# Mixture-of-experts stage by pair of experts: indirect DMA for the tokens, split-precision scatter inside the next group

## The chip, the cores and the metric

The kernel runs on one core of a Trainium2 chip. The metric is the device time of one execution in microseconds, the median of several. Engine names: TensorE (PE), VectorE (DVE), ScalarE (ACT), GpSimd (POOL), SyncE (SP).

## The reference

The input is 32 sequences of 256 tokens of 128 floats. First comes an attention layer with 16 heads between layer norms and a residual. Then, per sequence, a layer norm, a gate over 8 experts, and for each expert the 64 tokens with the highest affinity:

```python
affinity = transpose(softmax(einsum('bsd,ed->bse', x, gate_w)), (0, 2, 1))
gating, idx = top_k(affinity, k)                 # k = 64 of 256 tokens, for 8 experts
x_in = x[bidx, idx]
h = silu(einsum('bekd,eid->beki', x_in, w_gate)) * einsum('bekd,eid->beki', x_in, w_up)
x_e = einsum('beki,edi->bekd', h, w_down)        # inner width 512
out = zeros_like(x).at[bidx, idx].add(gating[..., None] * x_e)
```

The result is normalised again and added to the stage's input. Everything is float32.

## The kernel before

Three blocks follow each other. The attention block pipelines 32 sequences (steps of `run`), stores x1 and its norm xn to two scratch tensors in HBM, and finds the top 64 of the first 16 sequences. A short block (from 580 us) makes the affinities of the other 16 and splits the first expert weights into a high part rounded to fp32r and a low part. The third block, the expert stage, is the one that changes.

It works on 4 groups (NG) of 8 sequences (GB). Each engine has its own program in a fixed order written out by hand, and waits on semaphores; nothing is planned at run time. The prologue handles group 0's tokens, `body(0)` and `body(3)` are written out, and a hardware loop runs `body` for groups 1 and 2.

**Gather.** For a sequence, `pick_rows` (VectorE, L1233 through `one_hot`) writes one-hot rows, slot by token. TensorE transposes them (`transpose_pick`, L1340, eight bf16 transposes), ScalarE copies them out (`copy_pick`, L1162), and `gather` (L1353) multiplies them with the high and low part of the 256 tokens, which SyncE loaded (L1060), ScalarE rounded (L1156) and GpSimd subtracted (`split_lo`, L1100). `gathered_hi` and `gathered_lo` (L1166, L1248) leave the turned tokens of all 8 experts in `xeT_hi`, `xeT_lo`.

**Experts.** A group has 32 units n (NU): expert n // 4, inner tile n % 4, 512 columns (8 sequences of 64 slots). `gate_up` (L1366 to L1368) makes three fp32r products for the gate and three for the up weights, `gated` (L1181) the silu, and L1293 the product `hid`. There are two banks for each, so unit n + 2 waits for the product of unit n. After every 8 units, a pair of experts m, `down(m)` (L1380) is issued two units late. It is float32, 64 columns wide per expert, 128 instructions. `weighted` (L1268) multiplies by the gate values into `xe`.

**Scatter.** `put_rows` (L1233) writes one-hot rows again, `scatter` (L1395) sums the 4 pairs of a sequence in float32, in 16 passes. VectorE takes statistics (L1255, L1262), GpSimd the inverse root (`rstd_of`, L1108 to L1116), ScalarE normalises out of PSUM (`last_norm`, L1174), GpSimd adds x1 (`residual`, L1123), SyncE stores (L1087). Between two groups the scatter of sequence b alternates with the gather of sequence b of the next group.

In group 0 VectorE also does the eight top-k rounds of the late 16 sequences (`LATE_ROUNDS`), and GpSimd splits the weights of experts 2 to 7 (`split_weights`, L932).

Of the kernel before, what the change touches and what calls it, by code (L numbers as in the profile page):

```python
# [77 lines left out]
def build(nc, x, Wq, bq, Wk, bk, Wv, bv, Wo, bo, gamma, beta, gate, wg, wu, wd, pe_tab, out):  # L78
# [18 lines left out]
    with top:  # L97
# [7 lines left out]
        xn_dram = nc.dram_tensor("xn_scratch", (B, P, ST, D), F32, kind="Internal").ap()  # L105
# [9 lines left out]
        slot_gate = sb("slot_gate", [P, B, M])  # L115
        neghalf = sb("neghalf", [P, ST])
# [75 lines left out]
        def slot_copies(dve, done, r, src):  # L192

            for n, dst in enumerate((slot_token, slot_gate)):
                for half in range(2):
                    rows = slice(half * CAP, (half + 1) * CAP)
                    v = src[rows, n].rearrange("p (b m two) -> p b m two", m=M, two=2)
                    dve.tensor_copy(dst[rows, r * RB:(r + 1) * RB], v[:, :, :, half]).then_inc(done, 1)

# [6 lines left out]
        with ExitStack() as actx:  # L206
# [105 lines left out]
            with nc.Block() as block:  # L312
                @block.sync
                def _(sp):
# [5 lines left out]
                    def run(q, c):  # L320
# [49 lines left out]
                def _(pool):  # L370
# [8 lines left out]
                    def zeros():  # L379
# [4 lines left out]
                        pool.iota(iota[:], pattern=[[1, S]], base=0, channel_multiplier=0,  # L384
                                  allow_small_or_imprecise_dtypes=True).then_inc(consts, 1)
# [21 lines left out]
                    def run(q, c):  # L407
# [63 lines left out]
                        if on(q, c, -3):  # L471
                            pool.wait_ge(consts, 7)
# [144 lines left out]
                def _(dve):  # L617
# [68 lines left out]
                    def run(q, c):  # L686
# [3 lines left out]
                        for k in range(16):  # L690
# [63 lines left out]
                            if k == 15 and on(q, c, B):  # L754
                                dve.wait_ge(top_ps, 1)
# [210 lines left out]
        with ExitStack() as ectx:  # L966
# [5 lines left out]
            tok_pick = se("tok_pick", [P, GB, M])  # L972
            tok_put = se("tok_put", [P, GB, M])
            gat = se("gat", [P, GB, M])
            xn_rows = se("xn_rows", [P, NBX, ST, D])
            xn_hi = se("xn_hi", [P, 2, ST, D], F32R)
            xn_lo = se("xn_lo", [P, 2, ST, D], F32R)
            x1_rows = se("x1_rows", [P, NBX, ST, D])
            pick = se("pick", [P, 2, M, S], BF16)
            pickT = se("pickT", [P, 2, ST, M * P], F32R)  # L980
            xeT_hi = se("xeT_hi", [P, E, GB * CAP], F32R)
            xeT_lo = se("xeT_lo", [P, E, GB * CAP], F32R)
            silu = se("silu", [P, 2, GB * CAP])
            NBH = 3
            hid = se("hid", [P, NBH, IT, GB * CAP])

            put = wg_sb[:].rearrange("p e i -> p (e i)").rearrange("p (b m s) -> p b m s", b=NBX, m=M)
            xe = wu_sb[:].rearrange("p e i -> p (e i)").rearrange("p (m b d) -> p m b d", m=M, b=GB)
            est = se("est", [P, 2, ST, 6])
            emv = se("emv", [P, 2, ST, 2])  # L990
            eve = se("eve", [P, ST])
            negm = se("negm", [P, ST])
            ers = se("ers", [P, 2, ST])
            nmr = se("nmr", [P, 2, ST])
            zn = se("zn", [P, 2, ST, D])
            res = se("res", [P, 2, ST, D])
# [4 lines left out]
            ps_p = ps("ps_p", [P, ST, M * P], BF16, ectx)  # L1001
            ps_x = ps("ps_x", [P, ST, D], F32, ectx)


            ps_pt = (ps_p[:], ps_d[:, GB // 2:].rearrange("p b d -> p (b d)").bitcast(BF16).rearrange("p (t n) -> p t n", t=ST))
            ps_f = (ps_x[:], ps_d[:, 0:ST])

            ps_fl = ps_f + tuple(t[:].rearrange("p (t d) -> p t d", t=GB // 2)[:, 0:ST] for t in (ps_g[0], ps_u[0]))

            def sum_bank(b, follows):  # L1010
                return ps_f[b % 2] if follows else ps_fl[b % 4]

            xn_loaded = [sem(f"xn_loaded{n}") for n in range(NBX)]
            x1_loaded = [sem(f"x1_loaded{n}") for n in range(NBX)]
            hi_done, lo_done = sem("hi_done"), sem("lo_done")
# [450 lines left out]
```

## Time and profile before

| | us |
|---|---|
| median of 3 runs | 1026.24 (1025.31 to 1028.86) |
| profiled execution, its own time | 1025.26 |
| its span, first to last instruction | 1023.5 |
| PE, DVE, ACT, POOL busy | 934.0, 725.4, 597.9, 485.3 |
| expert block begins | 586.5 |
| first gate product of groups 0, 1, 2, 3 | 607.0, 712.1, 818.3, 922.1 |
| last down product | 990.3 to 997.5 |

Matmuls overlap in the pipeline, so what one costs is the distance between starts, not its duration. A bracket at the end of a timeline row holds the idle time ahead of the instruction and what ended it.

### The profile page before, as it was taken

Reading aid. Unit: us, or ns where it says so; the run is one execution under the profiler, and the core shown is the slowest. Engines: PE = TensorE matmul, PEld = TensorE weight load, DVE = VectorE, ACT = ScalarE, POOL = GpSimd, SP = SyncE. Lnnn points to the kernel's source line nnn. Section 1 sums busy time; section 2 is a strip of 40 time slices with the busy share of each in tenths; the row PEclk is TensorE's granted clock in tenths of the full one; section 3 lists DMA queues with packets and bytes.
Section 4 is the critical chain, followed back from the end, with each engine's and each line's share of the span. In section 5 each row is a group of like instructions: output and inputs, shape, how many; then the busy total and the mean of one; then the engine's idle time right before and its main releaser. Section 6 shows DMA issues by size and latency. Waiting matters only on the chain. (4 is left out here: it accounts for less than half of the span.)

```text
span 1023.5 us, 27865 instructions
## 1 busy us (share of the span) xinstructions
PE 934.0 (91%) x9758; PEld 625.7 (61%) x9758; DVE 725.4 (71%) x1697; ACT 597.9 (58%) x1068; POOL 485.3 (47%) x1014
## 2 busy tenths in 40 slices
PE   1589999999999999999997389999999899999995
PEld 1245555555555555555543258887888788878885
DVE  5458989898898898898897478548454744484433
ACT  1348888888888888888875284236223633263312
POOL 5525777777777777777644334017000700061006
PEclk9999999999999999999998599999999999999998
DMA  1323332332322322344421120002100210011002
GB/s 44 88 78 100 104 97 74 90 86 73 97 77 77 103 77 77 98 115 124 112 66 48 35 74 1 1 12 63 52 1 12 64 53 1 12 53 43 1 2 62
DMA packets 92952, 62.62 MB, mean 61 GB/s; under 512 B 7744, under 2 KB 90816, under 8 KB 92864
## 3 DMA queue, kind: packets, MB, share of 16 engines
q1 hardware_dynamic: 85040, 54.81, 19.2%
q10 hardware_dynamic: 7824, 6.63, 2.2%
q8 instruction: 56, 0.92, 0.4%
q14 instruction: 32, 0.26, 0.1%
HBM read 23.66 MB, written 12.58 MB: 35 GB/s over the span
## 5 line engine op out<-in xcount | busy, mean ns | idle before, releaser
L683 DVE TENSOR_REDUCE nm<-ps_s 128x4 f32<-128x1024 f32 x256 | 312.4, 1220 | 59.6 <-PE ps_s L806 56.3
L517 ACT ACTIVATE probs<-ps_st 128x1024 f32<-128x1024 f32 x256 | 261.8, 1023 | 24.5 <-PE ps_st L793 22.7
L1181 ACT ACTIVATE silu<-ps_g 128x512 f32<-128x512 f32 x128 | 76.6, 599 | 185.9 <-PE ps_g L1368 185.6
L1293 DVE TENSOR_TENSOR hid<-silu,ps_u 128x512 f32<-128x512 f32 x128 | 87.7, 687 | 129.6 <-PE ps_u L1368 124.9
L821 PE MATMUL ps_av<-probs,vst 128*32 128x256 f32 x2048 | 164.5, 393 | 1.7 <-ACT o_aug L539 1.3
L788 PE MATMUL ps_st<-qks 64*128 64x256 bf16 x1024 | 129.4, 276 | 0.0
L1100 POOL TENSOR_TENSOR xn_lo<-xn_rows,xn_hi 128x256 fp32r<-128x256 f32 x32 | 24.1, 759 | 220.2 <-ACT xn_hi L1156 220.2
L793 PE MATMUL ps_st<-nmT,picker 64*128 64x256 bf16 x1024 | 126.6, 271 | 0.0
L1380 PE MATMUL ps_d<-wd_sb,hid 128*64 128x128 f32 x2048 | 115.3, 273 | 2.2 <-DVE hid L1293 2.2
L1380 PEld LDWEIGHTS ps_d<-wd_sb,hid 128*64 128x64 f32 x2048 | 111.5, 137 | 7.5 <-issue 5.6
L806 PE MATMUL ps_s<-qks 64*128 64x256 bf16 x1024 | 101.8, 278 | 15.2 <-DVE nm L683 13.6
L399 POOL TENSOR_TENSOR rstd<-veps,neghalf 128x2 f32<-128x2 f32 x128 | 90.9, 711 | 5.3
L788 PEld LDWEIGHTS ps_st<-qks 64*128 64x128 bf16 x1024 | 49.6, 93 | 59.0 <-issue 38.9
L821 PEld LDWEIGHTS ps_av<-probs,vst 128*32 128x32 f32 x2048 | 40.7, 108 | 53.3 <-issue 36.9
L806 PEld LDWEIGHTS ps_s<-qks 64*128 64x128 bf16 x1024 | 39.7, 95 | 45.0 <-DVE nm L683 27.2
L393 POOL TENSOR_SCALAR veps<-mv 128x2 f32<-128x2 f32 x128 | 28.2, 221 | 65.2 <-issue 46.0
L1366 PE MATMUL ps_g<-xeT_hi,w_hi 128*128 128x512 f32 x128 | 53.2, 415 | 4.0 <-issue 2.0
L1108 POOL TENSOR_SCALAR eve<-emv 128x2 f32<-128x2 f32 x32 | 10.7, 333 | 93.1 <-DVE emv L1262 88.8
L793 PEld LDWEIGHTS ps_st<-nmT,picker 64*128 64x128 bf16 x1024 | 50.7, 96 | 3.2
L1368 PE MATMUL ps_g<-xeT_hi,w_lo 128*128 128x512 f32 x128 | 50.6, 395 | 0.0
L1367 PE MATMUL ps_u<-xeT_lo,w_hi 128*128 128x512 f32 x128 | 50.6, 395 | 0.0
L1368 PE MATMUL ps_u<-xeT_hi,w_lo 128*128 128x512 f32 x128 | 50.5, 395 | 0.0
(176 smaller groups left out, 1814.8 us busy)
## 6 DMA issues: line engine op xcount, KB each, us to landing
qks<-qk_part SPq DMA_DIRECT2D x192, 128.0 KB, 2.4
x_in<-x SPq DMA_DIRECT2D x32, 128.0 KB, 2.2
x_res<-x SPq DMA_DIRECT2D x32, 128.0 KB, 2.3
x_scratch<-x SPq DMA_DIRECT2D x32, 128.0 KB, 1.9
xn_scratch<-xn SPq DMA_DIRECT2D x32, 128.0 KB, 1.7
xn_rows<-xn_scratch SPq DMA_DIRECT2D x32, 128.0 KB, 2.2
x_rows<-x_scratch SPq DMA_DIRECT2D x32, 128.0 KB, 2.2
out<-res SPq DMA_DIRECT2D x32, 128.0 KB, 1.9
```

Of the source, the lines that this page charges most:

```text
L399: pool.tensor_tensor(out=rstd[n][:], in0=veps[n][:], in1=neghalf[:], op=ALU.pow).then_inc(rstd_done[n], 1)
L517: nc.scalar.activation(probs[:, u % 4], ps_st[u % 2][:], ACT.Exp, scale=SCALE).then_inc(exp_done, 1)
L683: dve.tensor_reduce(out=heads2[:, :, pair:pair + 2], in_=ps_s[:], axis=AX.X, op=ALU.max, negate=True).then_inc(max_done, 1)
L788: nc.tensor.matmul(ps_st[u % 2][:, g], ks[rows, c, i, kt * P:(kt + 1) * P], qs[rows, c, i, :], start=True, stop=False)
L793: last = nc.tensor.matmul(ps_st[u % 2][:, g], picker[rows, i], nmT[rows, c % 2], start=False, stop=True)
L806: last = nc.tensor.matmul(ps_s[:, f, n], qs[rows, cc, pair + n, t * P:(t + 1) * P], ks[rows, cc, pair + n, :], start=True, stop=True)
L821: last = nc.tensor.matmul(ps_av[32 * g:32 * g + 32, f], vst[:, c, kt, HH * f + i], probs[:, u % 4, g], start=(s2 == 0 and kt == 0), stop=( ...
L1181: nc.scalar.activation(silu[:, n % 2], ps_g[n % 2][:], ACT.Silu).then_inc(silu_done, 1)
L1293: dve.tensor_tensor(out=hid[:, e % NBH, it], in0=silu[:, n % 2], in1=ps_u[n % 2][:], op=ALU.mult).then_inc(hid_done, 1)
L1366: nc.tensor.matmul(bank[n % 2][:], hi, xeT_hi[:, e], start=True, stop=False)
L1368: nc.tensor.matmul(bank[n % 2][:], lo, xeT_hi[:, e], start=False, stop=True).then_inc(done, 1)
L1380: last = nc.tensor.matmul(ps_d[half * CAP:(half + 1) * CAP, b], hid[:, (2 * m + half) % NBH, it, b * CAP:(b + 1) * CAP], wd_sb[:, 2 * m + ...
```

## The change

Tokens reach SBUF as rows of the selected slots, one indirect DMA for each sequence and pair of experts, 128 rows of 512 bytes, issued by GpSimd. `slot_row` holds the row numbers. xn is stored in plain token order for that. TensorE turns the 128 rows of four sequences at a time (`turn`), ScalarE rounds the high part out of PSUM, VectorE subtracts it for the low part. One-hot gather rows, their transposes and the gather matmuls are gone. Gathers run up to three pairs ahead, a pair's transposes stand behind units 3 and 5 of the pair before.

The down product of a pair is issued behind unit 2 of the next pair, also across groups. Its weighted result is split into high and low parts (ScalarE, GpSimd), stored side by side, so that a scatter matmul in fp32r has 256 columns; ScalarE copies the low sum out and VectorE adds it to the high one. The scatter of group g stands behind units 6 to 9 and 11 to 14 of group g + 1, its normalisation behind units 11 to 14 and 16 to 19. One put mask of a sequence is one operation. The weight splitting of experts 2 to 7 moves to VectorE; the late rounds move. The loop over groups is written out.

```diff
+        slot_row = sb("slot_row", [P, B, M], U32)
+        batch_row = sb("batch_row", [P, B, M])
@@ slot_copies
+            dve.tensor_tensor(out=slot_row[:, bs], in0=slot_token[:, bs], in1=batch_row[:, bs], op=ALU.add).then_inc(done, 1)
@@ SyncE, attention
-                            sp.dma_start(scratch(xn_dram, b, cc), xn2[:, cc % 2]).then_inc(xn_stored[cc % 2], 16)
+                            sp.dma_start(x_rows(xn_dram, b, cc), xn2[:, cc % 2]).then_inc(xn_stored[cc % 2], 16)
@@ expert block
+            ps_t = ps("ps_t", [P, GB // 2, D], F32, ectx)
+            ps_x = ps("ps_x", [P, ST, 2, D], F32, ectx)
+            LATE_ROUNDS = (8, 9, 10, 11, 14, 16, 17, 18)
+            SCATTER = (6, 7, 8, 9, 11, 12, 13, 14)
+            SUM = tuple(n + 1 for n in SCATTER)
+            NORM = tuple(n + 5 for n in SCATTER)
+            PUT_EARLY, PUT_LATE = 26, 10
@@ GpSimd
+                    def gathers(pp, bs=range(GB)):
+                        g, m = divmod(pp, M)
+                        if pp >= NP:
+                            return
+                        if pp >= 2:
+                            pool.wait_ge(xt_ps, 2 * (pp - 1))
+                        if pp == NP // 2:
+                            pool.wait_ge(late_slots, 5)
+                        for b in bs:
+                            pool.indirect_dma_start(xg[pp % 2][:, b], None, rows, bass.IndirectOffsetOnAxis(slot_row[:, GB * g + b, m:m + 1], 0)
+                                                    ).then_inc(gathered[pp % 2], 16)
+                    def xe_lo(pp, half):
+                        pool.wait_ge(xehi_done, 2 * pp + half + 1)
+                        pool.tensor_tensor(out=xe[:, pp % M, bs, 1], in0=xw[:, half], in1=xe[:, pp % M, bs, 0], op=ALU.subtract
+                                           ).then_inc(xelo_done, 1)
...
+                    for pp in range(3):
+                        gathers(pp)
+                    for g in range(NG):
+                        if g:
+                            for half in range(2):
+                                xe_lo(M * g - 1, half)
+                        gathers(M * g + 3, range(0, 4))
+                        if g:
+                            rows_out(g - 1, range(0, 4))
+                        gathers(M * g + 3, range(4, 8))
+                        xe_lo(M * g, 0)
+                        if g:
+                            for b in (4, 5):
+                                rstd_of(g - 1, b)
+                            residual(g - 1, 4)
+                            rstd_of(g - 1, 6)
+                        xe_lo(M * g, 1)
+                        if g:
+                            residual(g - 1, 5)
+                            rstd_of(g - 1, 7)
+                            for b in (6, 7):
+                                residual(g - 1, b)
+                        for m in range(1, M - 1):
+                            gathers(M * g + 3 + m)
+                            for half in range(2):
+                                xe_lo(M * g + m, half)
+                        gathers(M * g + 3 + M - 1)
@@ ScalarE, per unit n (pp: pair, r: unit in it)
+                            if g and n in SUM:
+                                sum_lo(g - 1, SUM.index(n))
+                            if r == 3 and pp:
+                                xe_hi(pp - 1, 0)
+                                if n // PU != 1:
+                                    xe_hi(pp - 1, 1)
+                            if n == 2 * PU:
+                                xe_hi(M * g, 1)
+                            gated(NU * g + n)
+                            if not g and 2 <= n < E:
+                                first_part(n // 2 * 2, n % 2)
+                            if r in (3, 5) and pp + 1 < NP:
+                                turned_hi(pp + 1, (r - 3) // 2)
+                            if g and n in NORM:
+                                last_norm(g - 1, NORM.index(n))
@@ VectorE, per unit n
+                            if g and n in SUM:
+                                summed(g - 1, SUM.index(n))
+                            if r == 3 and pp:
+                                for half in range(2):
+                                    weighted(pp - 1, half)
...
+                            if g and n in SUM:
+                                last_aggr(g - 1, SUM.index(n))
+                            if r in (4, 6) and pp + 1 < NP:
+                                turned_lo(pp + 1, (r - 4) // 2)
+                            if n == PUT_EARLY:
+                                for b in range(NBX):
+                                    put_rows(g, b)
+                            if g and n == PUT_LATE:
+                                for b in range(NBX, GB):
+                                    put_rows(g - 1, b)
+                            if not g and 2 <= n < E:
+                                split_weights(dve, n // 2 * 2, n % 2)
@@ TensorE
+                    def turn(pp, half):
+                        if not half:
+                            pe.wait_ge(gathered[pp % 2], 16 * GB * (pp // 2 + 1))
+                        if pp or half:
+                            pe.wait_ge(xthi_done, 2 * pp + half)
+                            pe.wait_ge(xtlo_done, 2 * pp + half)
+                        for b in range(GB // 2):
+                            last = nc.tensor.transpose(ps_t[:, b], xg[pp % 2][:, half * GB // 2 + b], ident[:])
+                        last.then_inc(xt_ps, 1)
+                    def scatter(g, b):
+                        k = GB * g + b
+                        pe.wait_ge(put_done, k + 1)
+...
+                        ring = len(last_banks) if g == NG - 1 else 1
+                        if k >= ring:
+                            pe.wait_ge(sum_done, max(k - ring, GB * g - 1 if ring > 1 else 0) + 1)
+                        for t in range(ST):
+                            for m in range(M):
+                                last = nc.tensor.matmul(sum_bank(g, b)[:, t], put[:, b % NBX, m, t * P:(t + 1) * P], xe[:, m, b],
+                                                        start=m == 0, stop=m == M - 1)
...
+                        for n in range(NU):
+                            gate_up(g, n)
+                            if r == 2 and pp:
+                                down(pp - 1)
+                            if r in (3, 5) and pp + 1 < NP:
+                                turn(pp + 1, (r - 3) // 2)
+                            if g and n in SCATTER:
+                                scatter(g - 1, SCATTER.index(n))
+                    down(NP - 1)
+                    for b in range(GB):
+                        scatter(NG - 1, b)
```

## Rows read from the trace of the kernel before

**Rows 1.** Busy time by stretch: span, PE, PEld, DVE, ACT, POOL, PEclk, DMA share, GB/s.
```profile
565.00:590.00 25.00, 8.34 (x38) 5.71 (x38) 12.03 (x43) 7.04 (x16) 10.10 (x20) 0.50 0.13 42
607.00:712.10 105.10, 102.11 (x930) 86.68 (x931) 70.17 (x189) 43.77 (x75) 33.65 (x47) 1.00 0.06 18
...
818.20:922.10 103.90, 101.27 (x929) 86.76 (x929) 56.49 (x141) 38.65 (x71) 21.79 (x46) 1.00 0.10 30
```

**Rows 2.** Timeline of PE in group 1: start, us, engine, line, operation.
```profile
733.83 0.50 PE L1366 MATMUL ps_g<-xeT_hi,w_hi 128*128 128x512 f32 x1
...
745.16 7.21 PE L1380 MATMUL ps_d<-wd_sb,hid 128*64 128x128 f32 x128
752.30 0.49 PE L1366 MATMUL ps_g<-xeT_hi,w_hi 128*128 128x512 f32 x1
```

**Rows 3.** Timeline of PE between groups 2 and 3, one batch of eight.
```profile
895.24 2.00 PE L1395 MATMUL ps_x<-wu_sb,wg_sb 128*128 128x128 f32 x16
897.00 0.71 PE L1353 MATMUL ps_g<-pickT,xn_hi 128*128 128x512 f32 x2
...
898.02 0.62 PE L1340 MATMUL ps_p<-identb,pick 128*128 128x128 bf16 x8
898.48 2.00 PE L1395 MATMUL ps_d<-wu_sb,wg_sb 128*128 128x128 f32 x16
```

**Rows 4.** Timeline of PE in the attention stage, four float32 transposes.
```profile
314.20 0.66 PE L875 MATMUL misc<-ident,o_aug 128*128 128x128 f32 x4
314.79 0.28 PE L788 MATMUL ps_st<-qks 64*128 64x256 bf16 x2
```

**Rows 5.** Timeline at the start of the expert block, SyncE's queue and PE.
```profile
586.54 9.72 SPq L1060 DMA_DIRECT2D xn_rows<-xn_scratch  x8
...
607.00 0.47 PE L1366 MATMUL ps_g<-xeT_hi,w_hi 128*128 128x512 f32 x1 [0.83 <-ACT xeT_hi L1166]
```

**Rows 6.** Groups of instructions from 570 us: count | busy us, mean ns | idle, releasers.
```profile
L1293 DVE TENSOR_TENSOR hid<-silu,ps_u 128x512 f32<-128x512 f32 x128 | 87.7, 687 | 129.6 <-PE ps_u L1368 124.9 <-ACT silu L1181 2.3
L1181 ACT ACTIVATE silu<-ps_g 128x512 f32<-128x512 f32 x128 | 76.6, 599 | 185.9 <-PE ps_g L1368 185.6 <-DVE hid L1293 0.2
...
L1268 DVE TENSOR_TENSOR wu_sb<-ps_d,gat 128x512 f32<-128x512 f32 x32 | 21.9, 686 | 26.6 <-PE ps_d L1380 26.6
...
L1174 ACT ACTIVATE zn<-ps_x,nmr,ers 128x128 f32<-128x128 f32 x28 | 11.3, 453 | 29.3 <-POOL nmr L1116 29.3
...
L1255 DVE BATCH_NORM_STATS2 est<-ps_x 128x6 f32<-128x128 f32 x28 | 6.9, 286 | 10.8 <-PE ps_x L1395 10.7
...
L932 DVE TENSOR_TENSOR w_lo<-wu_sb,w_hi 128x1024 fp32r<-128x1024 f32 x1 | 1.2, 1215 | 0.0
```

**Rows 7.** Groups of instructions of POOL over the whole span, same columns.
```profile
L430 POOL TENSOR_TENSOR qk_rest<-qk,qk_part 128x512 f32<-128x512 f32 x32 | 37.1, 1158 | 23.1 <-ACT qk_part L559 23.0
...
L932 POOL TENSOR_TENSOR w_lo<-wg_sb,w_hi 128x1024 fp32r<-128x1024 f32 x4 | 9.5, 2378 | 12.8 <-ACT w_hi L926 12.8
```

**Rows 8.** A DMA issue on SyncE's queue, and the page's median landing time.
```profile
577.45 0.33 SPq L339 DMA_DIRECT2D xn_scratch<-xn  x1
...
xn_rows<-xn_scratch SPq DMA_DIRECT2D x32, 128.0 KB, 2.2
```

**Rows 9.** Timeline of DVE in group 0: four one-hot rows, twice.
```profile
622.85 4.38 DVE L1233 TENSOR_SCALAR wg_sb<-iota,tok_put 128x256 f32<-128x256 f32 x4
...
641.92 1.13 DVE L1233 TENSOR_SCALAR wg_sb<-iota,tok_put 128x256 f32<-128x256 f32 x4
```

**Rows 10.** Timeline of the end of the span, PE and POOL.
```profile
990.33 7.21 PE L1380 MATMUL ps_d<-wd_sb,hid 128*64 128x128 f32 x128 [0.85 <-DVE hid L1293]
...
1002.36 0.22 POOL L1108 TENSOR_SCALAR eve<-emv 128x2 f32<-128x2 f32 x1 [75.58 <-DVE emv L1262]
...
1015.65 0.22 POOL L1108 TENSOR_SCALAR eve<-emv 128x2 f32<-128x2 f32 x1
...
1017.93 0.22 POOL L1108 TENSOR_SCALAR eve<-emv 128x2 f32<-128x2 f32 x1
```

More of the change, by code:

```diff
@@ L971, in build @@
             NU = E * IT
[L972 to L981, printed above, removed]
@@ L1091, in _, with load_x1 @@
-                    groups(sp, prologue, body)
+                    def load_x1(k):
+                        if k >= 4:
+                            sp.wait_ge(res_done, k - 3)
+                        sp.dma_start(x1_rows[:, k % 4], x1_dram[k]).then_inc(x1_loaded[k % 4], 16)
+                    sp.wait_ge(wl_done, E)
+                    for k in range(4):
+                        load_x1(k)
+                    for k in range(B):
+                        sp.wait_ge(res_done, k + 1)
+                        sp.dma_start(out[k].rearrange("(t p) d -> p t d", p=P), res[:, k % 2]).then_inc(stored[k % 2], 16)
+                        if k + 4 < B:
+                            load_x1(k + 4)
@@ L1131, in body @@
-                    def body(g, follows):
-                        if first(g):
-                            for e in range(2, E, 2):
-                                for which in range(2):
-                                    split_weights(pool, e, which)
-                        if follows:
-                            for b in range(2):
-                                split_lo(g + 1, b)
-                        for b in range(GB):
-                            if follows and b + 2 < GB:
-                                split_lo(g + 1, b + 2)
+                    rows = xn_dram.rearrange("b s d -> (b s) d")
@@ new lines, in residual, with rows_out @@
+                    def residual(g, b):
+                        k = GB * g + b
+                        pool.wait_ge(zn_done, 2 * k + 2)
+                        pool.wait_ge(x1_loaded[k % 4], 16 * (k // 4) + 16)
+                        if k >= 2:
+                            pool.wait_ge(stored[k % 2], 16 * (k // 2))
+                        pool.tensor_tensor(out=res[:, k % 2], in0=zn, in1=x1_rows[:, k % 4], op=ALU.add).then_inc(res_done, 1)
+                    def rows_out(g, bs):
+                        for b in bs:
@@ L1330, in _ @@
-                    groups(dve, prologue, body)
+                                slot_copies(dve, late_slots, 1, ps_x[:, 0])
+                                dve.wait_ge(late_slots, 5)
+                    for half in range(2):
+                        weighted(NP - 1, half)
+                    for b in range(GB):
+                        summed(NG - 1, b)
+                        if b + NBX < GB:
+                            put_rows(NG - 1, b + NBX)
+                        last_aggr(NG - 1, b)
@@ L1397, in scatter @@
                         last.then_inc(f_ps, 1)
-                    def prologue():
-                        transpose_pick(0, 0)
-                        for b in range(GB):
-                            if b + 1 < GB:
-                                transpose_pick(0, b + 1)
-                            gather(0, b)
-                    def body(g, follows):
-                        pe.wait_ge(xehi_done, val(GB, g, GB))
-                        pe.wait_ge(xelo_done, val(GB, g, GB))
+                    for half in range(2):
+                        turn(0, half)
@@ L1431, in _ @@
-                    groups(pe, prologue, body)
+                            if r == 2 and pp:
[5 more added lines that the diff above has]
+                    down(NP - 1)
+                    for b in range(GB):
+                        scatter(NG - 1, b)
 def kernel(**inputs):
```

478 lines of the change are left out of this document (176 added, 302 removed).

## The prediction

> **What bounds the kernel now.** I read the busy time by stretch first. In the expert stage TensorE is busy 101 to 102 us of each group's 104 to 105 at full clock, VectorE 56 to 70, ScalarE 39 to 44, GpSimd 22 to 34 [rows 1]. So the stage costs what TensorE is given to do. TensorE's own timeline splits a group. Eight gate/up units take 733.83 to 745.16, the down product then runs to 752.30; from one pair's start to the next is 18.47 us, and 7.14 of it is the down product [rows 2]. Four pairs are 73.9 us; the other 30 of 103.9 are the routing between groups. There one batch costs, from start to start: scatter 895.24 to 897.00, 1.76 us; gather 897.00 to 898.02, 1.02; eight transposes of the one-hot rows 0.46 [rows 3]. Eight batches make 14.1 + 8.2 + 3.7 = 26.0 us, the rest is waits and loop entry.
>
> The change leaves gate, up and down alone and works on those 30 us. It also rewrites the two ends, which have their own limits: the way in (586.54 to 607.00, [rows 5]) and the way out (down product at 990.33, end of the span 1023.5).
>
> **TensorE's share.** Gather matmuls and one-hot transposes go: -11.9 us a group. Instead each pair has eight float32 transposes in two halves of four. Four of them in the attention stage take 0.59 us up to the next instruction [rows 4]; I take 0.55 a half, 4.4 a group. A scatter becomes 8 matmuls of 256 fp32r columns in place of 16 passes of 128. No row has that shape. Below it is the 128-column pass, 1.76/16 = 0.11 us (0.88 a batch); above, the 512-column one, 1.02/4 = 0.255 (2.04 a batch) [rows 3]. I take 0.127 plus an entry of 0.08 per batch, 1.10, close to the lower row, because the weight load is the same and only the columns double. A group is then 73.9 + 4.4 + 8.8 = 87.1 us before stalls.
>
> **VectorE and ScalarE.** A 128x512 pass out of PSUM costs 0.69 on VectorE and 0.60 on ScalarE, statistics 0.29 each, a normalising activation 0.45 each [rows 6]. Per group VectorE has 32 products (22.0), 8 gate multiplies and 8 low parts (11.0), 8 put masks in one 128x1024 operation each, priced as the low part of the weights, 1.22 (9.7), and sums with statistics (about 1.3 each, 10): 53 us of 87. ScalarE has 32 silus (19.2), 16 high parts (9.6), 8 low-sum copies (3) and 16 normalisations (7.2): 39. Neither binds on the total, so order decides. The put masks stand behind units 10 and 26, where the 7.1 us down product hides 4.9 us; without that cover they would cost about 3 us each. Between two scatters the one sum bank must be read: copy 0.4, sum 0.45 and three handovers, about 1.25 us, under the unit of 1.40: no stall, but 0.15 us of room.
>
> **GpSimd, the new load.** 128 indirect DMAs, 32 a group, none of them in this trace. Below, one costs what SyncE needs to issue a plain 128-row DMA, 0.33 us; above, GpSimd's longest operation here, 2.38 us [rows 7, 8]. Neither end is nearer in kind (issuing is what SyncE does, but GpSimd reads 128 offsets), so I take the middle, 1.35, and keep both ends. The rest a group: 8 low parts at 1.16 (the 128x512 row) and 8 times norm plus residual, 2.28 from the pitch of the way out [rows 7, 10]: 27.5. With 43.2 of gathers that is 70.7, plus waits inside its queue.
>
> The trace shows VectorE and GpSimd excluding each other: four one-hot rows beside GpSimd's weight split take 4.38 us, alone 1.13 [rows 9]. [...]
>
> The order costs something. Counting a group from its first unit: batch 3's normalisation stands behind unit 14 on ScalarE, so its residual ends at 46.1 us. Behind it in GpSimd's queue stand four gathers (5.4), a low part (1.16) and the norm of batch 4 (1.5): ready at 54.2. ScalarE asks for it behind unit 16, at 48.1, and unit 17's silu waits until 55.0. TensorE meanwhile has unit 18 and the down product up to 58.0, so most is hidden; the backlog of the norms of batches 5 to 7 (one residual buffer, about 2 us a turn) reaches units 20 to 22 and leaves 3.7 us. With 0.9 for a low part that is late for its second half of transposes, 4.6 us a group, 13.8 for three. Each 0.1 us more per gather adds 0.4 a group; at 0.33 about 1 is left.
>
> **The way in.** The block starts at 586.5 [rows 5]. Eight gathers 10.8, landing 2.2 as the plain load [rows 8], then twice transposes, high part, low part, about 2.6 each with a slow clock and handovers: 604.7. TensorE idles all this while; it was granted 0.50 of its clock from 565 to 590, where it was hardly used [rows 1], the lower level of 1.2 GHz, and the old start worked it warm before 607. I charge 2 us: 606.7. The gathers' bounds move this from 598.5 to 614.9. The splitting of the weights goes from GpSimd to VectorE, behind units 2 to 7: 0.69 + 1.22 + handovers against 1.40 a unit loses 0.5 six times, two low parts 0.7 each, less what double buffering absorbs; with the top-k rounds, now behind neighbouring units, and the 1.2 us that group 0 takes longer already [rows 1], 5.5 us (range 3 to 9). The shift of 512-byte rows in the store of xn, the extra iota and the one addition to slot numbers lie beside the attention stage: nothing, at most 0.5.
>
> **The way out.** From the last down product's start before, 990.33, the span runs 33.2 us, 26.0 behind its end; seven of the eight batches follow at GpSimd's 2.28 us [rows 10]. Both halves of low parts must now be made first, the first under the down product. The chain is multiply 0.7, high part 0.6, sum copy 0.4, sum and statistics 1.0, mask of batch 4 1.2, aggregate: norm of batch 0 at 4.9 us behind the product, the same as before (1002.4 - 997.5). But the first four batches now come at VectorE's 2.7 us each, the mask among them, 1.3 late in sum, and the last normalisation, residual and store add 1.1: 28.4 us. Bounds 25 to 31.
>
> **The sum.** 606.7 + 16 pairs x 18.47 (295.5) + 30 transposing halves x 0.55 (16.5) + 24 scatters x 1.10 (26.4) + 5.5 + 13.8 = 964.4, the end of the last down product; + 28.4 = 992.8 span. The profiled execution took 1025.26 over a span of 1023.5, so 994.6; the median of before is 0.98 above that execution: 995.5. I say 995, about 3.0% less.
>
> **Rivals.**
> First, cheap gathers and clean order: 0.6 us each, 1.5 us of stall a group, scatter 1.0. That is -6 at the start, -9.3, -2.4, and -1 for the clock: 976. The short plain issue speaks for it, 128 offsets per DMA against it. Chance 0.13.
>
> Second, the coupling is worse than my hand schedule: each of the 24 normalisations inside the units makes ScalarE, then VectorE, then TensorE late by another 0.6 to 0.8 us, since sum bank, low-sum buffer and residual buffer are single. 995 + 24 x 0.7 = 1012. For it: 0.15 us of room between scatters. Against it: four down products a group of 7.1 us cover. Chance 0.13.
>
> Third, the lock: put masks and gathers wait for each other, up to 9.7 us a group of GpSimd's queue, of which the three pairs that are gathered ahead absorb half: 3 x 4 = 12, 1007. Chance 0.07.
>
> Fourth, on the other side: GpSimd becomes the bound. All its work stands in one queue from 586.9: 4 x 27.5 = 110 of arithmetic, about 14 us a group in which it waits for ScalarE's normalisations with gathers stuck behind it (42), 10 for the last batch, its store and handovers, and 128 gathers of c: 749 + 128c. That reaches 1023.5 at c = 2.14 us. At 2.38, the top row, the span is 1054 and the time 1056. It decides from 2.1 us on. For it: nothing in the trace prices such a DMA. Against it: 2.14 is far above any GpSimd row but the 1024-element ones. Chance 0.11.
>
> Fifth, the gathers come near 2 us and the gain is eaten without more: within 3 us of 1026, 0.03.
>
> **How the numbers follow.** The forecast has 0.53 with a range of its own of 985 to 1004 (gathers 1.0 to 1.7). Differences under 0.3% can't be told from none here. Faster: 0.53 + 0.13 + 0.13 + 0.07 = 0.86; same 0.03; slower 0.11. The range of 975 to 1016 takes in the first three rivals and leaves out the last two and the forecast's edges.
>
> **What would show it.** Right: no gather matmuls, TensorE's pair pitch near 19 us in group 0 and 20 to 22 with scatters between units; a scatter of 1.0 to 1.1; the first gate unit near 605; gathers on GpSimd 1.0 to 1.7 us; ScalarE waiting for GpSimd's norm once behind unit 16 of each later group; GpSimd idle at the end of group 3. Wrong: gathers over 2 us, TensorE waiting for gathered rows at the transposes, VectorE's masks stretched far past 1.3, or 5 us and more a group lost around units 16 to 22.

## The result, and the profile after

The changed kernel takes 987.64 us (median of 4 runs, 986.34 to 989.07), the kernel before 1026.58 on the same chip: 0.9619 of it, 95% interval 0.9597 to 0.9641. The forecast was 995 with a range of 975 to 1016. The profiled execution took 987.37 over a span of 985.5, 38.0 less than before. The page opens with the busy time of each engine:

```profile
span 985.5 us, 26124 instructions
PE 876.8 (89%) x9246; PEld 575.2 (58%) x9246; DVE 701.1 (71%) x1501; ACT 587.9 (60%) x1068; POOL 613.6 (62%) x1137
```

TensorE lost 57 us of work, GpSimd gained 128. The busy time by stretch, for groups 1 and 2 from their first gate product to the next group's (columns as in [rows 1]):

```profile
681.80:771.80 90.00, 86.51 (x800) 73.64 (x801) 51.77 (x97) 36.93 (x72) 55.27 (x77) 1.00 0.17 47
771.80:861.80 90.00, 86.54 (x801) 73.67 (x801) 51.46 (x97) 36.91 (x72) 58.77 (x81) 1.00 0.18 48
```

A group costs 90.0 us instead of 104 to 106 [rows 1], and TensorE is still the busy one. The 38.0 us split in three: the first gate product comes at 603.91 instead of 607.00 (-3.1), from there to the end of the last down product are 353.9 us instead of 390.5 (-36.7), and behind it 27.7 instead of 25.9 (+1.8).

TensorE's timeline at the seam of groups 0 and 1 shows scatters between units:

```profile
698.20 0.63 PE L1326 MATMUL ps_t<-ident,wu_sb 128*128 128x128 f32 x4 [0.17 <-DVE xeT_lo L1224]
700.06 1.12 PE L1373 MATMUL ps_x<-xe,put 128*128 128x256 f32 x8
701.01 0.40 PE L1342 MATMUL ps_g<-xeT_hi,w_hi 128*128 128x512 f32 x1
```

A scatter takes 0.95 us to the next unit's start (1.03 behind units 11 to 14) and never waits for its bank. The down products start at 666.09, 686.06, 709.51, 732.86, 755.41 and 776.06: 19.97 us for a clean pair (no scatters in it), 23.45 and 23.35 for the two with four scatters each, then 22.55 and 20.65 for two without. Taken at face value, two halves of transposes are 19.97 - 18.47 = 1.50 and a scatter is a quarter of the difference between 23.4 and 19.97, 0.86 us, less than the 0.95 that the rows show. The experiment on the low parts shows why: 19.97 holds 0.78 us of waiting that the scatters cover. Against 19.97, 22.55 and 20.65 lose 2.6 and 0.7 us behind the scatters, 3.3 a group in groups 1 and 2; in group 3, where no gathers are left beside the last masks, only the 2.6.

The 2.6 begin as a wait on ScalarE, behind unit 16 (ScalarE's timeline, then TensorE's):

```profile
736.01 0.88 ACT L1179 ACTIVATE wu_sb<-wu_sb,nmr,ers 128x128 f32<-128x128 f32 x2 [5.84 <-POOL nmr L1098]
738.45 0.88 ACT L1179 ACTIVATE wu_sb<-wu_sb,nmr,ers 128x128 f32<-128x128 f32 x2 [1.07 <-POOL wu_sb L1106]
742.00 0.88 ACT L1179 ACTIVATE wu_sb<-wu_sb,nmr,ers 128x128 f32<-128x128 f32 x2 [2.19 <-POOL wu_sb L1106]
```

```profile
745.17 0.50 PE L1342 MATMUL ps_g<-xeT_hi,w_hi 128*128 128x512 f32 x1 [1.68 <-DVE hid L1285]
747.60 0.63 PE L1326 MATMUL ps_t<-ident,wu_sb 128*128 128x128 f32 x4 [0.77 <-DVE xeT_lo L1224]
```

Group 1 starts at 681.76, so norm(4) is ready at 54.25 into the group. GpSimd's timeline ahead of it shows the queue, a gather's two parts (0.94 us busy, then 0.30 to the next one's start), and 12.8 us in which GpSimd had nothing to do:

```profile
720.22 0.74 POOL L1106 TENSOR_TENSOR wu_sb<-wu_sb 128x256 f32<-128x256 f32 x1 [12.76 <-ACT wu_sb L1179]
...
728.17 1.10 POOL L1073 DMA_INDIRECT wu_sb<-xn_scratch,slot_row  x1 [0.16 <-issue]
729.58 0.94 POOL L1073 DMA_INDIRECT wu_sb<-xn_scratch,slot_row  x1 [0.30 <-issue]
...
732.08 0.94 POOL L1073 DMA_INDIRECT wu_sb<-xn_scratch,slot_row  x1 [0.30 <-issue]
733.05 1.28 POOL L1080 TENSOR_TENSOR xe<-wg_sb,xe 128x512 fp32r<-128x512 f32 x1
```

### The profile page after: what moved, and what is told of

Same layout as the page of the kernel before. It is cut to its first block and busy times, and to the rows that moved or that the text cites. A ratio compares the mean times of both kernels' runs of the same rounds, so it can differ in the third digit from the quotient of the medians.

```text
span 985.5 us, 26124 instructions
## 1 busy us (share of the span) xinstructions
PE 876.8 (89%) x9246; PEld 575.2 (58%) x9246; DVE 701.1 (71%) x1501; ACT 587.9 (60%) x1068; POOL 613.6 (62%) x1137
## 5 line engine op out<-in xcount | busy, mean ns | idle before, releaser
L814 PE MATMUL ps_s<-qks 64*128 64x256 bf16 x1024 | 102.0, 278 | 15.4 <-DVE nm L690 13.8
L1285 DVE TENSOR_TENSOR hid<-silu,ps_u 128x512 f32<-128x512 f32 x88 | 60.2, 685 | 68.4 <-PE ps_u L1344 34.8
L1073 POOL DMA_INDIRECT wu_sb<-xn_scratch,slot_row x64 | 65.4, 1022 | 30.3 <-issue 17.6
L1073 POOL DMA_INDIRECT wg_sb<-xn_scratch,slot_row x64 | 61.5, 961 | 25.0 <-issue 21.7
L1162 ACT CAST xe<-wg_sb 128x512 fp32r<-128x512 f32 x32 | 19.4, 616 | 92.7 <-DVE wg_sb L1235 92.7
L1355 PE MATMUL ps_d<-wd_sb,wg_sb 128*64 128x128 f32 x640 | 72.0, 273 | 0.0
L1080 POOL TENSOR_TENSOR xe<-wg_sb,xe 128x512 fp32r<-128x512 f32 x32 | 41.0, 1289 | 48.8 <-ACT xe L1162 48.6
L1355 PEld LDWEIGHTS ps_d<-wd_sb,wg_sb 128*64 128x64 f32 x640 | 69.6, 137 | 1.8 <-issue 1.8
L1342 PE MATMUL ps_g<-xeT_hi,w_hi 128*128 128x512 f32 x128 | 56.1, 438 | 10.1 <-DVE hid L1285 4.3
```

Of the source, the lines that this page charges most:

```text
L814: last = nc.tensor.matmul(ps_s[:, f, n], qs[rows, cc, pair + n, t * P:(t + 1) * P], ks[rows, cc, pair + n, :], start=True, stop=True)
L1073: pool.indirect_dma_start(xg[pp % 2][:, b], None, rows, bass.IndirectOffsetOnAxis(slot_row[:, GB * g + b, m:m + 1], 0)).then_inc(gathered[ ...
L1285: dve.tensor_tensor(out=hid[e % NBH][:, n % IT], in0=silu[:, n % 2], in1=ps_u[n % 2][:], op=ALU.mult).then_inc(hid_done, 1)
L1342: nc.tensor.matmul(bank[n % 2][:], hi, x_hi, start=True, stop=False)
L1355: last = nc.tensor.matmul(ps_d[half * CAP:(half + 1) * CAP, b], hid[(2 * pp + half) % NBH][:, it, b * CAP:(b + 1) * CAP], wd_sb[:, 2 * m + ...
```

## Experiments

### The order on GpSimd

```diff
-                        gathers(M * g + 3, range(0, 4))
+                        gathers(M * g + 3)
                         if g:
                             rows_out(g - 1, range(0, 4))
-                        gathers(M * g + 3, range(4, 8))
```

> All eight gathers of a pair stand ahead of the rows_out of batches 0 to 3, not four behind it. Theory (what stands behind unit 16 is norm(4), late because four gathers of 1.25 us are queued ahead of it on GpSimd): norm(4) is ready 5.0 us earlier, 49.3 us into a group instead of 54.2, ScalarE asks at 48.4, so its wait there falls from 5.8 us to about 0.9 and the 2.6 us that TensorE loses between two down products goes; three groups, 7 us less, 981. GpSimd idles 12.8 us ahead of residual(0), so the moved gathers cost nothing there. Rival (the loss is the turn-taking of ScalarE and GpSimd over one zn and one residual buffer, 2.3 us a batch, wherever it starts): the backlog moves but stays, 986 to 989.

Measured: 980.34 us, 7.3 less (0.9547 of before, 0.9525 to 0.9568). ScalarE's wait behind unit 16:

```profile
729.98 0.88 ACT L1178 ACTIVATE wu_sb<-wu_sb,nmr,ers 128x128 f32<-128x128 f32 x2 [0.74 <-POOL nmr L1098]
732.42 0.88 ACT L1178 ACTIVATE wu_sb<-wu_sb,nmr,ers 128x128 f32<-128x128 f32 x2 [1.07 <-POOL wu_sb L1106]
```

5.84 became 0.74, while the 1.07 and 2.2 of the turn-taking stayed. The pair of 22.55 us fell to 20.40, so the turn-taking and a late low part cost TensorE at most 0.4 a group. The four gathers were the main cause, and the rival (986 to 989) is wrong.

### The price of a gather

```diff
@@ gather_x2
                             pool.indirect_dma_start(xg[pp % 2][:, b], None, rows, ...).then_inc(gathered[pp % 2], 16)
+                            if b == 0 and pp:
+                                pool.wait_ge(xdummy, 16 * GB * pp)
+                            pool.indirect_dma_start(xdum[:, b], None, rows, ...).then_inc(xdummy, 16)
```

> Each of the 128 gathers is issued twice, the second time into a spare buffer, so that a row set costs GpSimd 2.5 us instead of 1.25. By the prediction's fourth rival GpSimd is then the bound and the span is 749 + 128 x 2.5 = 1069. If instead there is still room in its queue, only the way in (8 x 1.25 = 10 us) and the four gathers ahead of norm(4) (5 us in each of three groups) are paid: 987.6 + 10 + 15 = 1013.

> Every second gather is issued twice: 1.875 us a batch. GpSimd's total by the fourth rival is 749 + 240 = 989, still under TensorE's. Theory: the way in costs 4 x 1.25 = 5 us more and the two extra gathers ahead of norm(4) 2.5 us in each of three groups: 987.6 + 5 + 7.5 = 1000. Rival (GpSimd's queue has room and its order costs nothing): only the way in, 993.

In gather_x15 the second issue comes for even b alone, counts on the same semaphore as the first, and GpSimd has no wait of its own for it.

Measured: 1100.37 us with all doubled (a single execution), 1030.09 (1.0036 of before, 1.0016 to 1.0056) with half of them. Both lie outside what was expected: gather_x2 has a span of 1097.5 where the fourth rival's formula gave 1069, and gather_x15 is 30 us above the 1000 of its theory. The formula adds work, and takes no count of when GpSimd must be done; the theory counted one such moment a group, norm(4), and there is a second. With 1.875 us a gather TensorE waits at the seam of groups 1 and 2, for the low part of the last pair (L1084 in this kernel), which stands behind twelve issues of gathers:

```profile
805.25 0.94 POOL L1074 DMA_INDIRECT wg_sb<-xn_scratch,slot_row  x1 [0.30 <-issue]
806.21 2.49 POOL L1084 TENSOR_TENSOR xe<-wg_sb,xe 128x512 fp32r<-128x512 f32 x2
```

```profile
807.58 2.05 PE L1377 MATMUL ps_x<-xe,put 128*128 128x256 f32 x8 [7.29 <-issue]
```

The busy time by stretch right behind that wait, columns as in [rows 1]; the number before the last two is the granted clock:

```profile
807.50:812.00 4.50, 4.42 (x15) 3.87 (x16) 0.91 (x3) 0.97 (x2) 3.73 (x4) 0.50 0.10 28
```

So a long wait costs twice. TensorE stands still for 7.3 us and comes back at half its clock: the scatter takes 1.85 us from start to start instead of 0.95, the unit behind it 2.56 instead of 1.39. The pairs that hold this wait take 33.8 and 33.0 us instead of 23.5: 19.8, of which 5 are the clock. The pairs with the wait behind unit 16 grow by 4.3, 3.1 and 4.3: 11.7, again with stretches at 0.50 in them (752 to 759 us in group 1). The first gate product comes 3.6 later (4.9 counted from the first gather, as the theory had it), the next pair's rows 1.8 late, and other pairs lose 1.0. The span also ends 7.2 us after GpSimd's last addition, in the changed kernel 2.3; the last store had landed at 1022.7, and what these 5 us are stays open. In the changed kernel the same low part is finished at 784.42 and the scatter that needs it starts at 790.07, so there are 5.6 us of room at this place. So 0.6 us more per gather eats the whole gain: between 1.25 us (987.6) and 1.875 (1030.1) a straight line crosses 1026.6 near 1.82, an estimate, and not at the 2.14 of the prediction's fourth rival. As the time rises faster further out (1100.4 at 2.5), the crossing lies between 1.82 and 1.875.

### What fp32r is worth

```diff
-            put = se("put", [P, NBX, M, S], F32R)
-            xe = se("xe", [P, M, GB, 2, D], F32R)
+            put = se("put", [P, NBX, M, S])
+            xe = se("xe", [P, M, GB, 2, D])
@@ scatter
-    matmul(sum_bank(g, b)[:, t], put[...], xe[:, m, b],
+    matmul(sum_bank(g, b)[:, t, 0], put[...], xe[:, m, b, 0],
@@ sum_lo
-    copy(flo, sum_bank(g, b)[:, :, 1])
+    copy(flo, sum_bank(g, b)[:, :, 0])
```

> The scatter runs in float32 (put masks and weighted rows unrounded, 128 columns, four passes) at the same places inside the next group; the low part is still made, and the sum is added to itself instead of to the low sum. In the kernel before such a scatter took 1.76 us from start to start, in the changed kernel it takes 0.86 to 0.95. Theory (TensorE pays every scatter in full): 24 x 0.9 = 21.6 more inside the groups, the last eight run ahead of a pitch of 2.1 to 2.3 us on VectorE and GpSimd and cost about 1: 1010. Rival (a longer scatter also gives the single sum bank and ScalarE time, and takes back the stalls around units 16 to 22, 3 us a group): 1000 to 1003.

Measured: 1004.13 us (0.9781 of before, 0.9756 to 0.9806), 16.5 more. Its TensorE timeline at the end, where nothing holds the scatters back:

```profile
975.50 1.95 PE L1373 MATMUL ps_g<-xe,put 128*128 128x128 f32 x16
977.28 1.95 PE L1373 MATMUL ps_u<-xe,put 128*128 128x128 f32 x16
```

From start to start 1.78, close to the 1.76 in the kernel before [rows 3]. The pairs with four scatters take 26.7 and 26.4 us instead of 23.5 and 23.4, 0.79 more a scatter, 19.0 for 24 of them, and the pair behind them gives 0.8 a group back. 1004.13 lies between the theory (1010) and the rival (1000 to 1003), whose mechanism is there at a quarter of its size. Inside the groups fp32r is worth 16.5 of the 36.7 us; the low part is made in both forms, so this holds nothing of what the split costs. The other 20.2 come from the gather matmuls and one-hot transposes that are gone and from routing that no longer stops the units. These two weren't separated.

### The low parts

```diff
-                            if r in (4, 6) and pp + 1 < NP:
-                                turned_lo(pp + 1, (r - 4) // 2)
+                            if r in (3, 5) and pp + 1 < NP:
+                                turned_lo(pp + 1, (r - 3) // 2)
```

> On top of gathers_first (980.3). VectorE makes the low part of each half right behind the product of units 3 and 5, not one unit later. Theory: in a clean pair the two transposing halves cost 1.5 us, not 1.1, because the second half waits 0.17 for the first low part and the next pair's first unit starts 0.27 late for the second one. Both go: 0.44 x 15 pairs = 6.6 less, with the 0.6 that the low part costs behind unit 20 of three groups 1 to 2 more: 972 to 974. Rival: the low part then stands ahead of the product of units 4 and 6, which comes late by as much; with VectorE at 71% nothing is won, 979 to 982.

Measured: 972.27 us (0.9478, 0.9461 to 0.9495), 8.1 less than gathers_first. TensorE in the changed kernel around the second half of the transposes and at the next pair's first unit, then here at the same place:

```profile
677.70 0.39 PE L1344 MATMUL ps_u<-xeT_hi,w_lo 128*128 128x512 f32 x1
678.25 0.63 PE L1326 MATMUL ps_t<-ident,wg_sb 128*128 128x128 f32 x4 [0.17 <-DVE xeT_lo L1224]
...
681.26 0.39 PE L1344 MATMUL ps_u<-xeT_hi,w_lo 128*128 128x512 f32 x1
681.76 0.47 PE L1342 MATMUL ps_g<-xeT_hi,w_hi 128*128 128x512 f32 x1
```

```profile
675.84 0.40 PE L1343 MATMUL ps_u<-xeT_hi,w_lo 128*128 128x512 f32 x1
676.07 0.60 PE L1325 MATMUL ps_t<-ident,wg_sb 128*128 128x128 f32 x4
676.42 0.48 PE L1341 MATMUL ps_g<-xeT_hi,w_hi 128*128 128x512 f32 x1
...
679.03 0.39 PE L1343 MATMUL ps_u<-xeT_hi,w_lo 128*128 128x512 f32 x1
679.26 0.39 PE L1341 MATMUL ps_g<-xeT_hi,w_hi 128*128 128x512 f32 x1
```

0.55 and 0.50 from one start to the next became 0.23, and with the slower entry behind each such wait gone a clean pair fell from 19.97 to 19.19. So two halves cost 0.72 and not 1.50; the other 0.78 was waiting. The pairs with scatters gained less, 23.45 fell to 23.08 and 23.35 stayed: there a scatter stands behind the unit, and VectorE makes the low part meanwhile. So a scatter's price has to be read against 19.19 and not against 19.97. It is 3.9 and 4.2 us for four, 1.01 each. In the changed kernel TensorE waited for VectorE here although VectorE was 29% idle.

### The way in

```diff
+                    for _ in range(48):
+                        nc.tensor.transpose(ps_x[:, 0, 0], ident[:], ident[:])
                     for half in range(2):
                         turn(0, half)
@@ turn
-                        if not half:
-                            pe.wait_ge(gathered[pp % 2], 16 * GB * (pp // 2 + 1))
+                        pe.wait_ge(gathered[pp % 2][half], 16 * GB // 2 * (pp // 2 + 1))
```

> On top of gathers_first (980.3). Two edits on the way in: the first half of a pair's transposes waits for its own four gathers, and TensorE runs 48 idle transposes of the identity ahead of the first one. Theory of the halves: the first half (2.6 us from transposes to low part) goes under the last gathers, so the first gate product starts 2.6 us earlier after the last row lands. Theory of the clock: the first two gate/up units took 2.7 and 2.2 us instead of 1.4 and the transposes 1.1 instead of 0.6 at the lower clock; TensorE kept busy until then is warm, 2.2 + 0.5 less. Together 5.3: 975. Rival: the idle transposes don't raise the clock in time, only the 2.6: 978.

Measured: 978.79 us (0.954, 0.9523 to 0.9557), 1.6 less than gathers_first. From the first gather's issue to the first gate product are 14.1 us (587.19 to 601.28) instead of 16.7 (586.96 to 603.66), 2.6 less as expected. These distances are the thing to compare: over the runs the first gather starts anywhere from 585.8 to 588.4, while an unchanged way in takes 16.7 to 16.8 each time. The clock part failed. The busy time by stretch (the number before the last two is the granted clock):

```profile
586.40:590.00 3.60, 3.60 (x17) 3.60 (x18) 0.00 (x0) 0.00 (x0) 2.20 (x3) 0.50 0.06 18
590.00:593.70 3.70, 3.61 (x33) 3.37 (x31) 0.00 (x0) 0.00 (x0) 2.81 (x3) 0.99 0.23 58
593.70:598.70 5.00, 0.66 (x4) 0.42 (x4) 0.69 (x1) 0.59 (x1) 3.77 (x4) 0.82 0.20 52
601.20:604.00 2.80, 2.72 (x7) 2.17 (x8) 0.00 (x0) 1.15 (x2) 2.17 (x3) 0.50 0.18 47
```

The idle transposes raised the clock, ended at 593.6, and TensorE then stood still for 4 us; at the first gate product it was at 0.50 again (1.2 GHz) and stayed there to about 607, as it did without them. There were three slow units (2.70, 2.55, 1.66) where gathers_first had two (2.70, 1.57), 1.3 us more. That is no price of the idle transposes: low_early, whose way in is unchanged, has the same three (2.70, 2.56, 1.66), and mask_four only 2.70 and 1.49. When the clock rises behind the first gate product differs from run to run, by 1.5 us of time.

### The put masks

```diff
-                        dve.tensor_tensor(out=put[:, b % NBX], in0=iota (broadcast), in1=slot_token (broadcast), op=ALU.is_equal)
+                        for m in range(M):
+                            last = dve.tensor_scalar(out=put[:, b % NBX, m], in0=iota[:], scalar1=slot_token[:, k, m:m + 1],
+                                                     scalar2=None, op0=ALU.is_equal)
```

> On top of gathers_first (980.3). A sequence's put mask is four operations against one value per partition in place of one operation on two tensors. In the changed kernel four masks (4.9 us alone) took 7.3 us where GpSimd subtracted and gathered beside them, two gathers stretched from 0.94 to 1.8 and 1.9, and unit 29 was 0.6 late. Theory (only the form with two tensors excludes GpSimd): masks 1.1 a sequence, no gather over 1.1 us beside them, unit 29 in time, 3 x 0.6 and a little at the end less: 978. Rival (VectorE and GpSimd exclude each other in either form): stretches as before, 980 to 981.

Measured: 980.03 us (0.9556, 0.9539 to 0.9573), the same as gathers_first. VectorE's masks and GpSimd's queue beside them, first in gathers_first, then here; the first row of each is four sequences' masks with nothing beside them:

```profile
709.51 4.60 DVE L1242 TENSOR_TENSOR put<-iota,slot_token 128x1024 fp32r<-128x1024 f32 x4
...
753.12 7.30 DVE L1242 TENSOR_TENSOR put<-iota,slot_token 128x1024 fp32r<-128x1024 f32 x4
753.42 2.50 POOL L1080 TENSOR_TENSOR xe<-wg_sb,xe 128x512 fp32r<-128x512 f32 x2
756.08 1.77 POOL L1073 DMA_INDIRECT wu_sb<-xn_scratch,slot_row  x1 [0.16 <-issue]
758.16 1.94 POOL L1073 DMA_INDIRECT wu_sb<-xn_scratch,slot_row  x1 [0.30 <-issue]
```

```profile
708.26 4.26 DVE L1243 TENSOR_SCALAR put<-iota,slot_token 128x256 fp32r<-128x256 f32 x16
...
751.85 7.79 DVE L1243 TENSOR_SCALAR put<-iota,slot_token 128x256 fp32r<-128x256 f32 x16
752.14 2.52 POOL L1080 TENSOR_TENSOR xe<-wg_sb,xe 128x512 fp32r<-128x512 f32 x2
754.82 0.96 POOL L1073 DMA_INDIRECT wu_sb<-xn_scratch,slot_row  x1 [0.16 <-issue]
756.09 0.94 POOL L1073 DMA_INDIRECT wu_sb<-xn_scratch,slot_row  x1 [0.31 <-issue]
```

Half of each account holds. The gathers are stretched by masks on two tensors (1.77 and 1.94) and not by masks on one (0.96 and 0.94). The masks stand still for GpSimd's two subtractions in either form: 7.30 us where four sequences alone take 4.6, 7.79 where they alone take 4.26. The small masks are also held once for each gather, 0.55 instead of 0.34 us, every 1.26 us.

The equal time hides two differences in the traces. Unit 29 comes 1.07 us late in groups 1 and 2 instead of 0.60, which costs 0.5 each; and the way out is 26.6 us long instead of 27.7. From scatter to scatter it has 2.03 us instead of 2.11 there; the rest of the 1.1 wasn't traced.

The Trainium skill (SBUF — State Buffer, Who interferes with whom) infers that a VectorE operation on two tensors takes only the read side and leaves descriptor writing alone. The gathers here were held by such operations all the same, at 1.77 and 1.94 us. They also read 128 row numbers out of SBUF, so whether it is this reading or the writing that was held, no run here shows.

### The way out

```diff
@@ VectorE, last group, behind the statistics of sequences 6 and 7 and at the end
+    dve.tensor_tensor(out=res[:, k % 2], in0=zn, in1=x1_rows[:, k % 4], op=ALU.add)   # sequences 4 to 7
@@ GpSimd
-                    rows_out(NG - 1, range(GB))
+                    for b in range(GB):
+                        rstd_of(NG - 1, b)
+                        if 0 < b <= 4:
+                            residual(NG - 1, b - 1)
```

> On top of gathers_first (980.3). In the last group VectorE adds the residual of sequences 4 to 7, GpSimd keeps those of 0 to 3 and all inverse roots. Theory (GpSimd's 2.29 us a sequence sets the way out, 27.8 us behind the last down product): its part falls to 1.5, then ScalarE's normalisation and the addition take turns in about 1.8; four sequences, 2 us less, 978. Rival (the single zn buffer's round trip ScalarE, adder, ScalarE sets the pitch whoever adds): no change, 980.

Measured: 978.12 us (0.9539, 0.9522 to 0.9556), 2.2 less than gathers_first. Behind the last down product are 25.2 us instead of 27.7. ScalarE's last normalisations, in the changed kernel and here:

```profile
979.24 0.88 ACT L1179 ACTIVATE wu_sb<-wu_sb,nmr,ers 128x128 f32<-128x128 f32 x2 [1.69 <-POOL wu_sb L1106]
981.53 0.88 ACT L1179 ACTIVATE wu_sb<-wu_sb,nmr,ers 128x128 f32<-128x128 f32 x2 [1.41 <-POOL wu_sb L1106]
```

```profile
969.16 0.88 ACT L1181 ACTIVATE wu_sb<-wu_sb,nmr,ers 128x128 f32<-128x128 f32 x2 [0.42 <-POOL nmr L1098]
970.84 0.88 ACT L1181 ACTIVATE wu_sb<-wu_sb,nmr,ers 128x128 f32<-128x128 f32 x2 [0.81 <-POOL nmr L1098]
```

The pitch fell from 2.3 to 1.7: GpSimd's sum of root and residual had set it. What ends ScalarE's waits is now GpSimd's root (`nmr`).

### All together

> gathers_first, low_early, tail_split and the halves of way_in together, and the idle transposes so placed that TensorE has no gap of over 2 us before the first gate product: 48 ahead of the first half, 30 between the halves, 10 behind them. In way_in the 48 ended at 593.6, the granted clock had risen to 1.0 at 590 and was down at 0.50 again when the first gate product came. Theory (the clock follows what TensorE did just before): no cold unit, 2.5 less than way_in beside its 2.4 for the halves. The sum is 972.3 - 2.4 - 2.5 - 2.2 = 965. Rival (idle transposes can't hold the clock, it rises near 607 whatever is done): 968.

> combo with the put masks as four operations each. In mask_four the gathers beside the masks kept 0.94 us, but the masks themselves still took 7.8 us for four, held by GpSimd's subtraction. Theory: nothing on TensorE's path hangs on either form, 965 as combo. Rival: with the low parts earlier, VectorE is short of time behind the masks, and 0.5 us more per group costs 1.5: 966.5.

Measured: combo 964.23 us (0.9391, 0.9378 to 0.9405), combo_mask 965.06 (0.9399, 0.9383 to 0.9414), no difference between them that is clear of noise. The traces show what cancels: from the first gate product to the last down product combo_mask takes 1.9 us more, 1.6 of it in the two pairs behind the masks (20.5 us each instead of 19.6 and 19.9), as its rival had it, and 1.1 less behind it. combo is 23.4 us faster than the changed kernel. Its way in on TensorE:

```profile
593.96 3.44 PE L1391 MATMUL ps_x<-ident 128*128 128x128 f32 x30
598.39 0.66 PE L1338 MATMUL ps_t<-ident,wg_sb 128*128 128x128 f32 x4 [1.00 <-DMA wg_sb<-xn_scratch,slot_row]
598.89 1.26 PE L1394 MATMUL ps_x<-ident 128*128 128x128 f32 x10
600.50 0.47 PE L1354 MATMUL ps_g<-xeT_hi,w_hi 128*128 128x512 f32 x1 [0.36 <-issue]
```

The busy time by stretch over its longest gap and behind the first gate product:

```profile
597.00:598.40 1.40, 0.40 (x5) 0.16 (x3) 0.00 (x0) 0.00 (x0) 0.94 (x1) 1.00 0.15 47
600.50:604.00 3.50, 3.50 (x15) 2.89 (x16) 1.10 (x2) 1.68 (x3) 2.59 (x4) 1.00 0.19 52
```

With gaps of at most 1 us the clock stayed at 1.00 (2.4 GHz) and the first unit took 1.46 us instead of 2.70, in combo_mask too. So the cold units were TensorE's own idleness, as the prediction had it.

## Why the prediction held

By its steps, from the trace of the changed kernel:

| term | predicted | measured |
|---|---|---|
| first gate product | 604.7 | 603.9 |
| cold units | 2.0 | 2.2 (2.70 and 2.23 against 1.37) |
| 16 pairs x 18.47 | 295.5 | 295.5, unchanged |
| 30 transposing halves | 16.5 (0.55) | 10.8 (0.36, from low_early) |
| 24 scatters | 26.4 (1.10) | 24.2 (1.01, from low_early) |
| waits for low parts | 2.7 (0.9 a group, in the order stalls) | 8.1 (0.78 in a clean pair) |
| stalls of group 0 | 5.5 | 3.0 |
| order stalls, 3 groups | 13.8 (4.6, with the 0.9) | 9.1 (3.3, 3.3, 2.6) |
| the last down product's wait for its last unit | none | 0.9 |
| end of the last down product | 964.4 | 957.8 (the sum: 957.7) |
| way out | 28.4 | 27.7 |

**Right, mechanism and size.** GpSimd's gather came at 1.25 us where the middle of 0.33 and 2.38 was 1.35; no row priced it, so that the middle came so close is luck. The wait behind unit 16 was worked out as norm(4) ready at 54.2 and silu of unit 17 at 55.0; the trace has 54.25 and 55.04, and gathers_first shows that the four gathers are its main cause (6.4 of 7.7 us in three groups went). The way in and the way out are within 1 us. The scatter's 1.01 is near the 1.10 forecast: within one, the eight matmuls start 0.12 us apart, where I had put 0.127 and an entry of 0.08 on all.

**Off in size, and one wait missed.** The transposing half was 0.19 too dear: the four transposes priced from [rows 4] at 0.55 take 0.36 here. What the sum had too small is TensorE's wait for the low parts, which VectorE makes one unit later. I had counted one late low part a group; low_early shows 0.78 us in each clean pair, 0.37 where scatters cover half of it and none where they cover all, 8.1 in total. The errors are -5.7 for the halves, -2.2 for the scatters and +8.1 for the waits, and that they cancel is luck. The 6.9 us that are left are 0.8 at the first gate product, 2.5 in group 0 and 4.7 in the order stalls, against 0.2 more for cold units and 0.9 for the last down product's wait, which the kernel before has as well [rows 10]. That the double banks absorb more than I gave them is argued, not shown. (Group 0's 3.0: its first eleven units take 21.05, where steady ones take 17.0 and the cold clock 2.2; the next two pairs are 0.76 and 0.44 over 19.97.)

Three figures of the working don't follow from its rows. A pair with four scatters is by its own terms 18.47 + 1.1 + 4.4 = 24.0 us, so the sign "20 to 22" was set too low; 23.4 was measured. At 0.33 us a gather 4.6 - 4.1 = 0.5 of the order stall would be left, not 1. And a group before took 103.9 to 106.1 us, not 104 to 105.

**The rivals.** Clean order (976) didn't come by itself, but moving one line brought 980. The second, each normalisation 0.6 to 0.8 late, is wrong: the scatters between units have no wait at all. The third, the lock, is real and small: four masks are 2.7 us longer, two gathers 0.8 and 1.0, and TensorE waits 0.6 at unit 29 of groups 1 and 2, a pair 0.7 longer, against 4 a group in the rival. The fourth had the right engine and the wrong point: the break-even is near 1.82 us a gather, because GpSimd has due times at the seams, and not just a total.

## What to carry to other kernels

When work moves to an engine whose total has room, look for the places where its queue has a due time, and put the long issues into its idle stretches; the total gave 2.14 us as the break-even, the queue 1.82. A wait that lets TensorE's clock fall costs more than its length. When a row's price seems off, look at the start-to-start distances on both sides of it: 0.17 of wait in the bracket stood for 0.32 lost (0.55 instead of 0.23), and moving one small operation of VectorE a unit forward was worth 8 us. When two kinds of work alternate, price each in a run where nothing waits: the clean pair's hidden waits made the scatter look cheap. Idle matmuls ahead of a cold start helped when no gap up to the first real one was over 1 us, and didn't with one of 4 us.

## What the runs showed of the hardware

- An indirect DMA of 128 rows of 512 bytes holds GpSimd 0.94 us, and the next one starts 0.30 later: 1.25 us, the same in long rows and doubled; the first behind another kind of work takes 0.96 to 1.24.
- Beside the put masks on two tensors such an issue took 1.77 and 1.94 us, beside the weight splits of group 0 (two tensors, 1.22 us each) 1.31 to 1.46, beside masks on one tensor and a value 0.94 to 0.96. GpSimd's subtractions held VectorE's masks back in both forms.
- fp32r with 256 columns: 8 matmuls in 0.95 us, 0.12 from start to start; float32 with 128 columns: 16 passes in 1.78, 0.11 each. The split into high and low part, side by side in one matmul, nearly halves the scatter.
- The granted clock rose to 1.0 while TensorE did idle transposes, and was back at 0.5 before the next product when it then stood still for 4 us but for four transposes; with gaps up to 1 us it stayed. In gather_x15 it was at 0.5 when TensorE came back from 7.3 us of waiting; in the changed kernel, with waits of up to 1.7 us between units, it stayed at 1.0 from 608.5 to the end of the last down product.
